# An expert layer whose activated values stay in PSUM and are split from there

**Profiler page.** One profiled execution on the slowest core, in us unless ns is written; L12 is line 12 of the kernel. 1 busy time (PEld: TensorE's weight loads), 2 busy tenths in 40 slices (PEclk: granted clock), 3 DMA queues, 4 the chain that ended last, 5 costly groups with the idle time before them and its releaser, 6 DMA issues.

```text
span 79.2 us, 1262 instructions
## 1 busy us (share of the span) xinstructions
PE 71.5 (90%) x349; PEld 54.2 (68%) x350; DVE 68.0 (86%) x203; ACT 52.8 (67%) x114; POOL 35.3 (45%) x35
## 2 busy tenths in 40 slices
PE   4999999998924999968999999999999999999960
PEld 1333647996602799717888888888888888889950
DVE  2899889589999967699999999999999999973570
ACT  6107879656304999938997969989669979980000
POOL 5007256620000499980590870029935918077000
PEclk9999999999999858999999999999999999999999
DMA  0686879999900000005984000000000000000004
GB/s 2 161 248 171 186 216 343 351 330 333 282 24 0 0 4 0 0 8 143 326 297 162 0 4 8 0 0 0 0 0 0 0 0 0 0 0 8 0 6 126
DMA packets 9234, 7.40 MB, mean 93 GB/s; under 512 B 696, under 2 KB 7308, under 8 KB 9228
## 3 DMA queue, kind: packets, MB, share of 16 engines
q1 hardware_dynamic: 9228, 7.32, 30.6%
HBM read 7.04 MB, written 0.28 MB: 93 GB/s over the span
## 4 chain that ended last, share of the span: by engine, by line
PE 82%; DVE 13%; issue 1%; DVEq 0%
PE bank L968 18%; PE bank L972 18%; PE bank L969 17%; PE bank L833 8%; PE bank L837 7%; PE bank L1024 5%; PE bank L875 4%; PE bank L898 3%; DVE hidl L773 2%; PE bank L961 2%; DVE hidh L767 1%; DVE stats L632 1%; DVE x L569 1%; DVE x L627 1%; DVE zb L618 1%
## 5 line engine op out<-in xcount | busy, mean ns | idle before, releaser
L773 DVE TENSOR_TENSOR hidl<-probs,hidh 128x512 fp32r<-128x512 f32 x28 | 27.7, 1031 | 0.1
L413 ACT ACTIVATE probs<-bank,const_cols 128x512 f32<-128x512 f32 x32 | 21.7, 690 | 5.3 <-DVE hidl L773 5.1
L265 POOL TENSOR_TENSOR w1l<-w1s,w1h 128x512 fp32r<-128x512 f32 x8 | 11.3, 1416 | 18.1 <-DVE qn L636 9.9
L420 ACT CAST hidh<-probs 128x512 fp32r<-128x512 f32 x26 | 16.1, 617 | 0.7 <-PE bank L972 0.7
L968 PE MATMUL bank<-n2h,w1h 128*128 128x512 f32 (+1 forms) x36 | 14.2, 394 | 0.0
L303 POOL TENSOR_TENSOR pT<-pT 128x512 f32<-128x512 f32 x5 | 8.6, 1718 | 12.5 <-DVE pT L784 12.4
L969 PE MATMUL bank<-n2h,w1l 128*128 128x512 f32 (+1 forms) x36 | 13.8, 384 | 0.0
L972 PE MATMUL bank<-n2l,w1h 128*128 128x512 f32 (+1 forms) x36 | 13.8, 382 | 0.0
L972 PE MATMUL bank<-hidl,w2h 128*128 128x512 f32 x28 | 11.0, 393 | 0.9 <-DVE hidl L773 0.9
L968 PE MATMUL bank<-hidh,w2h 128*128 128x512 f32 x28 | 11.1, 397 | 0.1
L969 PE MATMUL bank<-hidh,w2l 128*128 128x512 f32 x28 | 11.0, 393 | 0.0
(11 more groups left out here) (121 smaller groups left out, 111.7 us busy)
## 6 DMA issues: line engine op xcount, KB each, us to landing
w1s<-in_L_ffn_w_dram SPq DMA_DIRECT2D x8, 256.0 KB, 6.1
w2s<-in_L_ffn_w_dram SPq DMA_DIRECT2D x8, 256.0 KB, 6.1
weight_all<-weight_rows SPq DMA_DIRECT2D x7, 256.0 KB, 4.9
kv<-in_ctx_dram SPq DMA_DIRECT2D x2, 256.0 KB, 3.4
xs<-in_x_dram SPq DMA_DIRECT2D x2, 128.0 KB, 2.2
out_dram<-result SPq DMA_DIRECT2D x2, 128.0 KB, 1.8
mixw<-in_L_ffn_mix_w_dram SPq DMA_DIRECT2D x1, 64.0 KB, 1.8
mixb<-in_L_ffn_mix_b_dram SPq DMA_DIRECT2D x1, 64.0 KB, 3.4
```

What stands on the lines that cost most here:

```text
L265: nc.gpsimd.tensor_tensor(w1l[:, e], w1s[:, e], w1h[:, e].bitcast(F32), ALU.subtract).then_inc(w1l_ready, 1)
L413: nc.scalar.activation(hid[:, n % H_BUFS], chunk_ps(n)[:], ACT.Silu, bias=const_cols[:, n:n + 1]).then_inc(hid_ready, 1)
L420: nc.scalar.copy(hidh[:, n % H_BUFS], hid[:, n % H_BUFS]).then_inc(hidh_ready, 1)
L773: nc.vector.tensor_tensor(hidl[:, n % H_BUFS], hid[:, n % H_BUFS], hidh[:, n % H_BUFS].bitcast(F32), ALU.subtract).then_inc(hidl_ready, 1)
```

**Old kernel.**

| | us |
|---|---|
| median of 3 runs | 81.3 (81.06 to 81.88) |
| the profiled execution | 80.94 |
| its span in the trace | 79.2 |
| TensorE busy, of the span | 71.5 (90%) |
| VectorE busy | 68.0 (86%) |
| ScalarE busy | 52.8 (67%) |
| GpSimd busy | 35.3 (45%) |

**Reference program.**

```python
h = jax.nn.silu(jnp.einsum('td,edf->tef', flat, w1) + b1)   # 512 tokens, 8 experts, 512 hidden values each
y = jnp.einsum('tef,efd->ted', h, w2) + b2
out = jnp.einsum('te,ted->td', combine, y)                  # combine: the two picked experts' weights, else 0
return res + out.reshape(B, S, D)
```

**Change tried.** The result of SiLU goes back into the PSUM bank that it was read from, for all chunks but the last expert's, whose result still goes to SBUF. The high and the low half are made from the bank. The bank of a chunk is therefore free for `hidden` of a later chunk when its low half is made, where before it was free after SiLU; SiLU no longer waits for a buffer of activated values. The high and low halves have six buffers each, where they had four.

```diff
-    H_BUFS = 4
+    H_BUFS = 6
...
+        def activated(n):
+
+            return chunk_ps(n)[:] if n < LAST else hid[:, n % FC]
...
             def silu(n):
                 act.wait_ge(hid_mm, n + 1)
-
-                if n >= H_BUFS:
-                    act.wait_ge(hidl_ready, n - H_BUFS + 1)
-                nc.scalar.activation(hid[:, n % H_BUFS], chunk_ps(n)[:], ACT.Silu,
+                nc.scalar.activation(activated(n), chunk_ps(n)[:], ACT.Silu,
                                      bias=const_cols[:, n:n + 1]).then_inc(hid_ready, 1)
...
-                nc.scalar.copy(hidh[:, n % H_BUFS], hid[:, n % H_BUFS]).then_inc(hidh_ready, 1)
+                nc.scalar.copy(hidh[:, n % H_BUFS], activated(n)).then_inc(hidh_ready, 1)
...
                 if n < DVE_HIGH:
                     dve.wait_ge(hid_ready, n + 1)
-                    nc.vector.tensor_copy(hidh[:, n], hid[:, n]).then_inc(first_hidh_ready, 1)
+                    nc.vector.tensor_copy(hidh[:, n], activated(n)).then_inc(first_hidh_ready, 1)
...
-                nc.vector.tensor_tensor(hidl[:, n % H_BUFS], hid[:, n % H_BUFS], hidh[:, n % H_BUFS].bitcast(F32),
+                nc.vector.tensor_tensor(hidl[:, n % H_BUFS], activated(n), hidh[:, n % H_BUFS].bitcast(F32),
                                         ALU.subtract).then_inc(hidl_ready, 1)
...
                 else:
-                    pe.wait_ge(hid_ready, n - H_BANKS + 1)
+                    pe.wait_ge(hidl_ready, n - H_BANKS + 1)
...
-                        last = nc.tensor.matmul(last_y_ps[i][:, 0:D], hid[:, n % H_BUFS, i * P:(i + 1) * P],
+                        last = nc.tensor.matmul(last_y_ps[i][:, 0:D], hid[:, n % FC, i * P:(i + 1) * P],
```

**Predicted.** The prediction took TensorE to bound the kernel from about 36 us. It summed 81.3 us, 0.85 for the later hidden(7) and 0.2 for stalls in the middle to about 82.3 us, with a range of 81.2 to 84.0.

**After the run.** The kernel now needs 4.0% more time.

The changed kernel took 85.22 us as the median of four runs (83.97 to 87.06), against 81.21 us before (81.06 to 81.88). The ratio is 1.040, with a 95% interval of 1.024 to 1.056. Slower was forecast; the loss, 4.0 us, is nearly four times the forecast one. The profiled execution took 85.26 us, with a span of 83.5 us against 79.2. The medians take all runs, while the ratio leaves out those more than 1.5% above the fastest of their kernel.

The account below looks back on a forecast made before the run.

Parts of the forecast that it names:

- VectorE's savings don't reach the end: From about 36 us, TensorE is always busy and never waits for VectorE, so VectorE's savings alone are worth nothing.
- PSUM sources free VectorE of GpSimd: At the experts' start, bank operands cut the first rounding (1.16 us) and subtraction (1.65) to about 0.69; low half near 34.5.
- the wait at hidden(7): hidden(7) needs chunk 3's low half: six VectorE operations from 33.01 us, 4.05 us, so it starts near 37.1, 0.85 us later.
- the small stalls in the middle: In the middle, VectorE's insertions (weights, weighing, last bias) can stall TensorE for another 0.2 us or so.
- the fall of the clock: TensorE idles some 2.4 us before hidden(7); its clock may then drop to 0.50, adding about 1.6 us, chance one in four.

**Why the prediction of 82.3 us was wrong.**

**The main cause.** The change frees a bank when the low half of its chunk is made and no longer after SiLU. hidden(7), TensorE's product with the first weights for the eighth chunk, takes the bank of the fourth chunk, so TensorE stands still for some 2.3 us until VectorE has made four low halves. That costs twice: the chunk starts 0.79 us later than before, and TensorE's clock falls to half behind the idle time. The ten matmuls from there took 3.98 us where they took 2.32, 1.66 us more, of which 0.1 goes with the wait and the rest with the clock. With the idle time filled by matmuls of zeros, and an earlier one too, the change took 81.86 us, 0.5 above the kernel before. With chunks 7 to 11 on other banks (chunk 7 on that of chunk 0), so that hidden(7) waits for the first low half alone, the change took 80.43 us against 84.49 as it is.

**Right: VectorE's savings don't reach the end.** The prediction took TensorE as the bound from 36 us on. The low halves fell from 1031 to 688 ns each, and TensorE was busy for 10.0 of the 10 us from 50 to 60 us before and after.

**Right: PSUM sources free VectorE of GpSimd.** The first low half was forecast for about 34.5 us. Beside GpSimd's work, its subtraction took 0.69 us where it had taken 1.65, and the matmul that reads it started at 34.51 us. All 28 subtractions take 0.67 to 0.69 us. The Trainium skill, "SBUF — State Buffer", section "SBUF: two separate sides", says that VectorE and GpSimd share one pair of SBUF ports, which an instruction holds to its end, and that a VectorE instruction with two SBUF inputs needs it against a GpSimd instruction that reads SBUF; the traces agree, as with one input in PSUM the long ones are gone.

**Right: the wait at hidden(7).** Two copies and four subtractions at 0.69 us were counted as 4.05 us, and hidden(7) as 0.85 us late. It started 3.97 us after the start of the first copy and 0.79 us late.

**Right, within 0.1 us: the small stalls in the middle.** 0.2 us were forecast for VectorE's other operations between the low halves. One stall of 0.27 us was found, behind the last-bias operation.

**Wrong: the clock was left out of the sum.** This is the step that failed. The prediction named the fall of the clock, priced it at 1.6 us (1.66 measured), and gave it one chance in four. Yet in the profile before, an idle time of the same length, 2.4 us, stood with the clock at 0.50 behind it; this was the only precedent of its length there, and it spoke for the fall. Both traces of the change show the fall, and no run of the change as it is took less than 83.57 us. With it in the sum the forecast would have been about 84.0 us; the 1.2 us from there to the measured 85.22 are taken up under what stays open. The fall isn't certain either. Of 26 later executions of the kernel before, six had a mean clock of 0.997 or more, so it hardly fell in those at all; and with nothing but the later wait put into the kernel before, the traced execution had no fall behind that 2.4 us. With the earlier idle time filled with zeros, twelve executions of the change fell into eight of 81.48 to 82.96 us at full mean clock and four of 83.47 to 83.82 at 0.979, one of which was traced and shows the fall behind hidden(7). With both idle times filled, all ten took 81.63 to 82.36 us. The Trainium skill, "TensorE: Matmul & The Clock Gate", section "What's actually happening", says that the clock depends on how busy TensorE has recently been. The traces agree: behind the idle time before hidden(7) the granted clock was 0.50, and with zeros in it 1.00.

**What stays open.** The traced execution of the change that came to the experts on time has a span 2.9 us over the one before, and 2.7 of it are explained. The medians are 3.2 and 4.0 us apart. In two of the eight traces of this study (the first of the change, and the one with only the later idle time filled) the low clock ahead of the experts lasted longer than in the kernel before, and the experts started 1.4 and 1.7 us later. In the first that is the difference between its span, 83.5 us, and the 82.1 of the other. But a lower mean clock doesn't always go with a longer time: of the 26 later executions of the kernel before, 14 had a mean clock of 0.956 to 0.958, against 0.978 in its trace, and 13 of these took 80.88 to 82.18 us, where the 12 at 0.978 and above took 80.89 to 81.56. Where in them the clock was low isn't known. Why the kernel before hardly shows longer times (30 runs in all, one above 82.2 us) while the change does wasn't settled; the code ahead of the experts is the same.

**What to carry to other kernels.**

When a buffer is to be held longer, look for the first reuse in the engine's fixed order, not at the steady rate: here the steady rate was fine and the eighth chunk lost nearly all of the time. Give the first reuse the buffer that comes free first; the same change then made the kernel 1.2% faster (0.5 to 2.0%) instead of 3 to 4% slower. Price an idle time of TensorE with the clock behind it, by the nearest idle time of that length in the profile, and put it in the sum where such a precedent exists. One trace shows that the clock can fall there and not how often; the mean clocks of several executions, set beside their times, show that.

**What the runs showed of the hardware.**

- An idle time of TensorE before a full stretch can cost more than itself: after 2.0 to 2.3 us idle the matmuls came every 0.43 us and not every 0.23 us, for eight or nine of them.
- Whether the clock falls after such an idle time differs between executions of one kernel: where TensorE had been kept busy ahead, four of twelve had a mean clock of 0.979 and took 1.7 us more, and the one of them that was traced shows the fall there.
- Nine matmuls of zeros in a wait delayed nothing (hidden(7) at 36.80 us against 36.82) and, with the earlier idle time filled too, the mean clock was 0.997 or more in all ten runs.
- For float32 on VectorE, a subtraction of 128x512 values with one operand in PSUM took 0.67 to 0.69 us, whatever GpSimd did; with both in SBUF it took 0.67 us alone and 1.65 to 1.8 us beside GpSimd. Rounding went the other way where GpSimd was quiet: 0.41 us from SBUF, 0.67 from PSUM.
